# First stage of a fused graph network kernel: transposes of the hidden activations moved from TensorE to DMA

**Trace summary.** The page is one execution under the profiler, slowest core; times in us unless marked ns, Lnnn a source line. Parts: engine busy times, 40 slices in busy tenths (PEclk is TensorE's granted clock), DMA queues, the critical chain, the costliest instruction groups (busy, mean ns, idle before and its releaser), DMA issues. The chain is left out here.

```text
span 872.8 us, 24394 instructions
## 1 busy us (share of the span) xinstructions
PE 727.8 (83%) x7911; PEld 506.4 (58%) x7911; DVE 569.3 (65%) x1894; ACT 558.9 (64%) x1156; POOL 382.4 (44%) x408
## 2 busy tenths in 40 slices
PE   2999999999589999559999953899985699999982
PEld 1566666666323333136666631677765598888882
DVE  4688888887625554555555525899975467777762
ACT  2677777777567777257777723577654467777771
POOL 4565665565205666700000018778710024444444
PEclk9999999999689999779999985555555699999997
DMA  3911110100000111236666731111100577777771
GB/s 90 235 40 36 36 30 24 36 18 2 24 1 26 40 37 40 76 119 222 229 237 231 269 113 44 39 34 34 38 1 0 214 257 279 274 270 264 268 264 37
DMA packets 99703, 98.86 MB, mean 113 GB/s; under 512 B 18444, under 2 KB 71604, under 8 KB 99640
## 3 DMA queue, kind: packets, MB, share of 16 engines
q1 hardware_dynamic: 94576, 88.89, 30.4%
q0 software_dynamic: 4096, 8.40, 3.1%
q10 hardware_dynamic: 968, 0.79, 0.3%
HBM read 20.71 MB, written 14.16 MB: 40 GB/s over the span
## 5 line engine op out<-in xcount | busy, mean ns | idle before, releaser
L564 POOL TENSOR_TENSOR WORK<-WORK,NEGH 128x4 f32<-128x4 f32 (+1 forms) x144 | 116.1, 810 | 207.7 <-DVE WORK L989 131.3
L638 POOL DMA_INDIRECT WORK<-rows_out,POS x64 | 63.6, 994 | 165.9 <-DMA rows_out<-XN 148.4
L1220 DVE TENSOR_TENSOR XN<-XN 128x512 f16<-128x512 f32 x72 | 49.9, 692 | 54.8 <-ACT XN L838 54.8
L1432 PE MATMUL PS<-WORK,XN 128*128 128x128 f16 (+1 forms) x544 | 80.2, 210 | 0.0
L1433 PE MATMUL PS<-WORK,XN 128*128 128x128 f16 (+1 forms) x544 | 79.6, 208 | 0.0
L1434 PE MATMUL PS<-WORK,XN 128*128 128x128 f16 (+1 forms) x544 | 79.4, 207 | 0.0
L742 ACT ACTIVATE WORK<-PS 128x512 f16<-128x512 f32 x64 | 38.2, 597 | 51.7 <-PE PS L1434 51.2
L776 ACT ACTIVATE WORK<-X,WORK 128x128 f32<-128x128 f32 x128 | 52.6, 489 | 29.0 <-DVE WORK L1005 29.0
L622 POOL DMA_INDIRECT rows_in<-XN,POS x64 | 62.4, 975 | 18.7 <-issue 17.7
L924 ACT ACTIVATE PS<-PS 128x512 f32<-128x512 f32 x64 | 37.6, 588 | 49.6 <-PE PS L1434 49.5
L835 ACT ACTIVATE XN<-PS,FB 128x512 f32<-128x512 f32 x72 | 48.8, 678 | 29.5 <-PE PS L1434 29.5
(11 more groups left out here) (306 smaller groups left out, 2636.8 us busy)
## 6 DMA issues: line engine op xcount, KB each, us to landing
WORK<-WEXP SPq DMA_DIRECT2D x72, 288.0 KB, 2.5
XN<-WEXP SPq DMA_DIRECT2D x64, 256.0 KB, 2.4
WORK<-WEXP SPq DMA_DIRECT2D x32, 256.0 KB, 2.4
XN<-rows_in SPq DMA_DIRECT2D x72, 64.0 KB, 1.8
rows_out<-XN SPq DMA_DIRECT2D x18, 256.0 KB, 2.9
X<-x SPq DMA_DIRECT2D x16, 256.0 KB, 2.7
WEXP<-WEXP SPq DMA_DIRECT2D x16, 256.0 KB, 2.3
SLOT<-WEXP SPq DMA_DIRECT2D x16, 256.0 KB, 2.3
```

The source lines that it names most:

```text
L564: nc.gpsimd.tensor_tensor(dst, src, NEGH[:, 0:k], ALU.pow).then_inc(s_out, 1)
L638: nc.gpsimd.indirect_dma_start(out=C_Y[g.parity][:, t], out_offset=None, in_=ROWS_OUT[:, :], in_offset=bass.IndirectOffsetOnAxis(ap=POS[:, ...
L1220: nc.vector.tensor_tensor(S_HL[q.parity][:, c], S_H[:, c], S_HH[q.parity][:, c], ALU.subtract).then_inc(S["h_lo"], 1)
L1432: nc.tensor.matmul(dst, lhs[0], rhs[0], start=start, stop=False)
```

**Timings so far.**

| | before |
|---|---|
| time, median of three runs (lowest to highest) | 874.08 us (872.15 to 875.27) |
| the profiled execution, its own time / its span | 874.57 us / 872.8 us |
| TensorE busy | 727.8 us, 83% |
| VectorE busy | 569.3 us, 65% |
| ScalarE busy | 558.9 us, 64% |
| GpSimd busy | 382.4 us, 44% |
| TensorE busy tenths, 40 slices of 21.8 us | `2999999999589999559999953899985699999982` |
| granted TensorE clock, tenths of full speed | `9999999999689999779999985555555699999997` |
| DMA busy tenths | `3911110100000111236666731111100577777771` |

**Task.**

```python
neighbor_sum = jnp.einsum('bnm,bmd->bnd', adjacency, x)      # x is layer-normalised
agg = epsilon * x + neighbor_sum
h = jnp.einsum('bnd,dh->bnh', agg, W1) + b1                  # 128 -> 512
h = jax.nn.silu(_rmsnorm(h, rms_weight))
out = jnp.einsum('bnh,hd->bnd', h, W2) + b2                  # 512 -> 128
...
x = x + _L0_gnn_ref(_layernorm(x, axis=-1), adj, ...)
x = x + _L0_ffn_ref(_layernorm(x, axis=-1), ...)
x = x + _L1_gnn_ref(_layernorm(x, axis=-1), adj, ...)
x = x + _L1_ffn_ref(_layernorm(x, axis=-1), ...)
```

**Patch.** The fp32 activations are now split before they are transposed: ScalarE copies the high half from SBUF, VectorE subtracts the low half, both into one fp16 buffer of 1024 columns a tile (two such buffers), and one transposing DMA of SyncE's queue a tile writes the eight 128x128 blocks, turned, into one of four buffers, from which TensorE takes the second product five tiles behind the first. The two PSUM banks that held TensorE's transposes now serve the first products, which have four banks. The adjacency transposes and their high half are made one group sooner, the input loads are issued between the transposing DMAs, three groups ahead, the residual sum one group later, and the next stage waits for the last second product.

```diff
--- before.py
+++ after.py
@@ -217,6 +217,7 @@
 
         a2 = Carve(WORK[:, 0:WORK_A])
         A_XN = [a2.take(PER, D) for _ in range(2)]
+        A_TURNED = [a2.take(2 * CH, P, dt=F16) for _ in range(PER)]
         A_XH = [a2.take(PER, D, dt=F16) for _ in range(2)]
         A_XL = [a2.take(PER, D, dt=F16) for _ in range(2)]
         A_GH = [a2.take(WIDE, dt=F16) for _ in range(2)]
@@ -233,8 +234,7 @@
         hidden_at = a2.at
 
         A_H = [a2.take(HID) for _ in range(4)]
-        A_HH = [a2.take(CH, P, dt=F16) for _ in range(2)]
-        A_HL = [a2.take(CH, P, dt=F16) for _ in range(2)]
+        A_HALVES = [a2.take(2, HID, dt=F16) for _ in range(2)]
         A_JUNK = [a2.take(HID, dt=F16) for _ in range(2)]
 
         rows = Carve(WORK[:, hidden_at:])
@@ -242,7 +242,7 @@
         M_ROWA = rows.take(ROWS_A, dt=F16)[0:2, :]
         EPSI = rows.take(P)
         S_ROWB = a2.take(n_rows - ROWS_A)[0:2, :]
-        M_ROWB = a2.take(n_rows - ROWS_A, dt=F16)[0:2, :]
+        M_ROWB = late.take(n_rows - ROWS_A, dt=F16)[0:2, :]
         assert a2.at <= WORK_A
 
 
@@ -343,6 +343,7 @@
         piece_scaled, piece_lo = sem("piece_scaled"), sem("piece_lo_ready")
 
         load = [sem("load_even"), sem("load_odd")]
+        turned = [sem(f"A_turned_{t}") for t in range(PER)]
         store = [sem("store_even"), sem("store_odd")]
 
 
@@ -352,7 +353,7 @@
             "adjT", "adj_hi", "adj_lo",
             "agg", "agg_hi", "agg_lo",
             "h", "sq", "seps", "rs", "norm",
-            "silu", "hT", "hT_hi", "hT_lo",
+            "silu", "h_hi", "h_lo",
             "y", "x1")}
         B = {k: sem("B_" + k) for k in (
             "mv", "veps", "rstd", "nb", "xn", "xT", "xT_hi", "xT_lo",
@@ -449,7 +450,24 @@
                     sp.dma_start(S_EXP[:, L1_PIECE:, FF + c * D:FF + (c + 1) * D],
                                  ew2_in.rearrange("e (c p) d -> c p e d", p=P)[c]).then_inc(w_experts_l1, 16)
 
-            over_groups(sp, a_load, 4, 0)
+            def a_turn(g, t):
+                n = g.tile(t)
+                sp.wait_ge(A["h_lo"], n + 1)
+                reached(sp, A["y"], n - 3)
+                sp.dma_start(A_TURNED[t], A_HALVES[t % 2].rearrange("p a b -> p (a b)"), transpose=True).then_inc(turned[t], 16)
+
+            def a_body(g):
+                for t in range(PER):
+                    g2, t2 = behind(g, t, 2)
+                    if g2.live():
+                        a_turn(g2, t2)
+                    if t == 1 and g.plus(3).live():
+                        a_load(g.plus(3))
+
+            for n in range(3):
+                a_load(Group(0, n))
+            for n in range(GROUPS + 1):
+                a_body(Group(0, n))
 
             sp.wait_ge(zeroed, 1)
             spare = BLOCKS - TILES
@@ -739,17 +757,18 @@
                         reached(act, A["rs"], n - 1)
                         reached(act, A["sq"], n - 1)
 
-                        nc.scalar.activation(A_JUNK[t % 2], PS[:, 2 + t % 2, :], ACT.Square, scale=UNSCALE * HID ** -0.5,
+                        nc.scalar.activation(A_JUNK[t % 2], PS[:, 2 + t, :], ACT.Square, scale=UNSCALE * HID ** -0.5,
                                              accum_out=A_SS[t % 2]).then_inc(A["sq"], 1)
-                    if t == 0 and g.plus(1).live():
-                        adj_hi(g.plus(1))
+                    if t == 3 and g.plus(2).live():
+                        adj_hi(g.plus(2))
                     g1, t1 = behind(g, t, 1)
                     g2, t2 = behind(g, t, 2)
                     if g2.live():
                         n = g2.tile(t2)
-                        act.wait_ge(A["hT"], n + 1)
-                        reached(act, A["y"], n - 1)
-                        nc.scalar.activation(A_HH[t2 % 2], PS[:, 4 + t2 % 2, :].rearrange("p (a b) -> p a b", b=P), ACT.Copy).then_inc(A["hT_hi"], 1)
+                        act.wait_ge(A["silu"], n + 1)
+                        before, tb = behind(g2, t2, 2)
+                        reached(act, turned[tb], before.n * 16 + 16)
+                        nc.scalar.activation(A_HALVES[t2 % 2][:, 0], A_H[t2], ACT.Copy).then_inc(A["h_hi"], 1)
                     if t == 0 and g.plus(1).live():
                         xn_hi(g.plus(1))
                     if t == 1 and g.plus(-1).live():
@@ -767,6 +786,7 @@
             xn_hi(Group(0, 0))
             near_hi()
             agg_hi(Group(0, 0))
+            adj_hi(Group(0, 1))
             over_groups(act, a_body, 2, 1)
 
 
@@ -1039,8 +1059,8 @@
                     if g1.live():
                         n = g1.tile(t1)
                         dve.wait_ge(A["rs"], n + 1)
-                        reached(dve, A["hT"], n - 3)
-                        nc.vector.scalar_tensor_tensor(A_H[t1], PS[:, 2 + t1 % 2, :], A_RS[t1 % 2][:, 0:1], RMSW[:],
+                        reached(dve, A["h_lo"], n - 3)
+                        nc.vector.scalar_tensor_tensor(A_H[t1], PS[:, 2 + t1, :], A_RS[t1 % 2][:, 0:1], RMSW[:],
                                                        ALU.mult, ALU.mult).then_inc(A["norm"], 1)
                     if t == 2 and g.plus(2).live():
                         a_stats(g.plus(2))
@@ -1049,17 +1069,16 @@
                         nc.vector.tensor_scalar(A_SE[t % 2], A_SS[t % 2], RMS_EPS, None, ALU.add).then_inc(A["seps"], 1)
                     if t == 3 and up.live():
                         a_agglo(up)
-                    if t == 1 and up.live():
+                    if t == 0 and up.live():
                         a_adjlo(up)
                     if g2.live():
                         n = g2.tile(t2)
-                        dve.wait_ge(A["hT_hi"], n + 1)
-                        reached(dve, A["y"], n - 1)
-                        nc.vector.tensor_tensor(A_HL[t2 % 2], PS[:, 4 + t2 % 2, :].rearrange("p (a b) -> p a b", b=P), A_HH[t2 % 2], ALU.subtract).then_inc(A["hT_lo"], 1)
+                        dve.wait_ge(A["h_hi"], n + 1)
+                        nc.vector.tensor_tensor(A_HALVES[t2 % 2][:, 1], A_H[t2], A_HALVES[t2 % 2][:, 0], ALU.subtract).then_inc(A["h_lo"], 1)
                     if t == 1 and up.live():
                         a_deg(up)
-                    if t == 3 and g.plus(-1).live():
-                        a_out(g.plus(-1))
+                    if t == 1 and g.plus(-2).live():
+                        a_out(g.plus(-2))
                     if isinstance(g.n, int) and g.n == GROUPS and t == 0:
                         dve.wait_ge(A["agg"], GROUPS)
                         dve.wait_ge(A["x1"], 1)
@@ -1088,7 +1107,7 @@
             near_lo()
             a_stats(g0.plus(1))
             a_agglo(g0)
-            over_groups(dve, a_body, 2, 1)
+            over_groups(dve, a_body, 2, 2)
 
 
             def b_stats(g):
@@ -1466,8 +1485,7 @@
             def a_body(g):
                 up = g.plus(1)
                 for t in range(PER):
-                    g2, t2 = behind(g, t, 2)
-                    g3, t3 = behind(g, t, 3)
+                    g5, t5 = behind(g, t, 5)
                     if t == 2 and up.live():
                         a_aggregate(up)
                     if g.live():
@@ -1476,37 +1494,30 @@
                             pe.wait_ge(A["agg_lo"], g.n + 1)
                             if isinstance(g.n, int) and g.n == GROUPS - 1:
                                 late_transposes()
-                        reached(pe, A["norm"], n - 1)
-                        dst = PS[:, 2 + t % 2, :]
+                        reached(pe, A["norm"], n - 3)
+                        dst = PS[:, 2 + t, :]
                         s = slice(t * P, (t + 1) * P)
                         nc.tensor.matmul(dst, ONE2[:], brow("gb1", 0, HID), start=True, stop=False)
                         product(dst, (A_GH[g.parity][:, s], A_GL[g.parity][:, s]), (GW1[0][:], GW1[1][:]), start=False).then_inc(A["h"], 1)
-                    if t == 0 and up.live():
-                        a_transpose(up)
-                    if g2.live():
-                        n = g2.tile(t2)
-                        pe.wait_ge(A["silu"], n + 1)
-                        reached(pe, A["hT_lo"], n - 1)
-                        for c in range(CH):
-                            last = nc.tensor.transpose(PS[:, 4 + t2 % 2, c * P:(c + 1) * P], A_H[t2][:, c * P:(c + 1) * P], IDENT[:])
-                        last.then_inc(A["hT"], 1)
-                    if g3.live():
-                        n = g3.tile(t3)
-                        pe.wait_ge(A["hT_lo"], n + 1)
-                        if t3 == 0:
-                            reached(pe, A["x1"], g3.n - 1)
-                        dst = PS[:, 6 + g3.parity, t3 * D:(t3 + 1) * D]
+                    if t == 3 and g.plus(2).live():
+                        a_transpose(g.plus(2))
+                    if g5.live():
+                        pe.wait_ge(turned[t5], g5.n * 16 + 16)
+                        if t5 == 0:
+                            reached(pe, A["x1"], g5.n - 1)
```

(8 more changed lines are left out.)

**Effect.** Run time went up by 1.1%.

| | before | after |
|---|---|---|
| time, median (lowest to highest) | 874.02 us (872.15 to 875.27) | 882.55 us (880.46 to 887.09) |
| ratio to before, 95% interval | | 1.0106 (1.0063 to 1.015) |
| span of the profiled execution | 872.8 us | 885.0 us |
| start of the squares of the 9th / 61st / 64th tile | 48.8 / 211.1 / 219.0 us | 58.0 / 226.0 / 232.2 us |
| period of a group, 9th to 61st tile | 12.48 us | 12.92 us |

The kernel became 1.06% slower, 8.5 us by the medians; the profiled pair lies 12.2 us apart, since the profiled run of the changed kernel is the slowest of its four. The squares of ScalarE, one a tile, are a good milestone: the changed kernel is 9.2 us late at the ninth tile, loses another 5.7 us by the 61st, and keeps 13.2 us at the last. What comes after the last square takes 1.0 us less than before.

What follows compares the result with a forecast made beforehand. TensorE's in-order stream was taken to bound the first stage at 3.08 us a tile. A gain of 13 to 16 us against about 4 us of longer drain summed to -10 us, 864 us, range 848 to 906.

Steps and rivals of the forecast that it cites:

- VectorE and ScalarE keep their work, now read from SBUF: First stage: the halves stay one copy (0.594 us) and one subtraction (0.687 us) a tile, now read from SBUF.
- TensorE's stream bounds the stage, and its relief is worth 0.2 to 0.25 us a tile: First stage, 3.08 us a tile: dropping four fp32 transposes (estimated 0.45 us a tile) was to gain 13 to 16 us.
- VectorE becomes the bound at 2.54 us a tile, a ceiling of 34 us: First stage after TensorE's relief: VectorE limits the pace, so the gain is at most 0.54 us x 64 tiles.
- A transposing transfer up to 4 us is hidden: First stage, two buffers of halves: two tiles cover copy, subtraction and transfer; above 4 us the transfer sets the pace.
- The strongest way to a slower kernel: a 6 us transfer sets the pace, 910 us: First stage: at least 3.65 us a tile, 36 us more over 64 tiles; same-queue input loads worsen it; slower overall 0.39.
- 4 us for a longer drain: End of first stage: second products lie five tiles behind and the next stage waits for the last, about 4 us lost.

**Why the prediction was wrong.**

The kernel was forecast to take 864 us, faster, and took 882.55 against 874.02. The range (848 to 906) held the time, the direction was wrong. **The main cause: the change moved the fp32 operand of VectorE's low-half subtraction from PSUM to SBUF, and VectorE's subtraction with both operands in SBUF and GpSimd's operations hold each other up. With silu's result written to PSUM, so that the subtraction reads it there again, and the rest of the change in place, the kernel took 865.43 us, 0.9927 (0.9892 to 0.9961) of the kernel before, where the changed kernel stands at 1.0106.** The second cause, worth about 5 us, is the start: the first transposing DMA stood behind 2 MB of weights.

In what follows "a group" is four tiles of the first stage and its period the mean time from one group to the next, between ScalarE's squares of the 9th and the 61st tile: 12.48 us before, 12.92 after.

- *"VectorE and ScalarE keep their work, now read from SBUF."* This step failed, and it decided the sign; GpSimd stands nowhere in the prediction. The subtraction's own mean rose little, from 687 to 748 ns. But GpSimd's busy time in 160 us rose from 94.6 to 112.6 us, from 7.7 to 9.0 us a group, and GpSimd stands between the engines twice: its power operation lies between a tile's square and its scaling, its split between a group's normalisation and its aggregation. With the operand back in PSUM the busy time is 7.6 us a group and the period 11.37 us instead of 12.92. By what chain of waits 1.4 us more of GpSimd become 1.55 us of the period was not followed. Looking at which memory an operand lies in, and not only at how many bytes it has, would have raised the question.
- *TensorE's stream bounds the stage, and its relief is worth 0.2 to 0.25 us a tile.* Not borne out for the relief alone. With three of the four transposes of a tile left out of the old kernel, the period fell from 12.48 to 12.09 us, 0.10 us a tile, and the time by 4.1 us (ratio 0.9952, 0.991 to 0.9994). TensorE was listed busy 96% of the stretch, and taking 14 us off that was still worth so little. The whole new schedule (transposes on DMA, four banks, five tiles of slack, adjacency sooner) is worth more, 12.48 to 11.37 us a group or 0.28 us a tile, once the contention is gone; which of its parts gives the rest was not tried apart.
- *VectorE becomes the bound at 2.54 us a tile, a ceiling of 34 us.* Not reached: VectorE is busy 132.4 us of 160 after as before, 132.3. With silu in PSUM it comes near: busy 10.4 us a group of 11.4, that is 2.6 us a tile where a tile takes 2.84.
- *A transposing transfer up to 4 us is hidden.* Right: its median was 3.1 us, and ScalarE and TensorE waited for none in the changed kernel between 60 and 215 us.
- *The strongest way to a slower kernel: a 6 us transfer sets the pace, 910 us.* The kernel was slower by another way. (The 910 us lie outside the stated range, which ends at 906.) What was named beside it, loads on the same queue, did count, though not those of each group: ScalarE waited 11.7 us for the first transfer, issued at 39.2 us behind the weights of the last layer and landed 7.2 us later. With these 2 MB loaded at 7 us, the time was 877.24 us (1.0054, 1.0027 to 1.008, instead of 1.0106); with them three groups later, a wait of 6.9 us came there and the time stayed at 883.1. A wait of 4.2 us for the first transfer remained.
- *4 us for a longer drain.* About half: from the last square to the next stage's first expert logits it is 24.7 us before and 26.8 after, and in it TensorE waits 4.2 us in all for the last transposing transfers.
- The granted clock fell with the pace. Between 60 and 220 us it was 1.00 before, 0.89 after, 0.99 with silu in PSUM. In the changed kernel it fell from 2.4 to 1.2 GHz at about 83, 110 and 212 us, for instance, each time after TensorE had stood idle for 1.6 to 2.0 us ahead of a group's first product. This is a small part of the loss: the six groups of the changed kernel that ran wholly at 2.4 GHz took 12.73 us on average, the other seven 13.09, against 11.37 with silu in PSUM.

The sum by the starts of the squares in the profiled pair: +9.2 us at the start, +5.7 us for the pace over 52 tiles, -2.7 us given back behind it, 12.2 us, where the medians differ by 8.5. With both causes mended, the kernel took 859.35 us against 873.15 (0.9857, 0.9811 to 0.9902). That this lies near the 864 of the forecast does not bear out its sum: the kernel is another one, and of the 0.28 us a tile that its pace gained, relief of TensorE by three of four transposes gave 0.10 where it was tried alone.

**What to carry to other kernels.**

When an operation is moved off an engine, look at what memory its neighbours read afterwards. Here a VectorE tensor_tensor that read PSUM never took more than 0.69 us beside GpSimd, while the same one with both operands in SBUF took up to 1.56 us in the changed kernel, or made GpSimd's operation wait; leaving the intermediate in a free PSUM bank was worth 17 us. A queue that becomes part of a tile's pipeline must be clear of bulk loads; put them where the queue is idle, since three groups later the wait only moved. And prove a bound by taking a part of its work away before building on it: 14 us less of TensorE's listed time were worth 4 us.

**What the runs showed of the hardware.**

- GpSimd's and VectorE's operations on SBUF excluded each other for most of the overlap. A mask product of 1.27 us grew to 1.80 under a 0.69 us subtraction; a 0.69 us subtraction grew to 1.56 under a mask product that it overlapped for 1.02 us; a power operation on 128x1 grew from 0.54 to 0.98. With one operand in PSUM nothing grew: no subtraction above 0.69 us, no mask product above 1.29. VectorE's scaling, which reads PSUM and a constant, was at 0.73 to 0.75 us in every kernel. The Trainium skill states the contention in "GPSIMD Engine Reference", section 1, Specifications: the SBUF interfaces are shared with VectorE, with contention for instructions "with two SBUF inputs". This case's trace agrees, with the numbers just given; which of the two pays depends on who came first.
- A DMA that transposes a 128x1024 fp16 buffer within SBUF occupied SyncE's queue for 1.23 us (an adjacency load of 64 KB: 0.6) and landed after 3.1 us, where the plain 256 KB loads of x landed after 2.9 in the same run.
